# The gate convolution's last tap on VectorE, and the last low part of q and k ahead of the scans

## What was changed

TensorE adds taps 0 to 5 of the gate convolution, 12 products in a chunk. For tap 6, VectorE reads G[h] and the shifted input, multiplies by the tap's weight, adds and writes G[h] back (`last_tap`); the gate's tanh waits for that through a new semaphore, gate_full. VectorE builds 12 diagonals instead of 14. `residue(3)` stands ahead of `scan` in VectorE's list and `high(3)` ahead of `tanh_gate(1)` in ScalarE's. TensorE's gate products are divided anew between the other pieces.

```diff
--- before.py
+++ after.py
+PE_TAPS = TAPS - 1
...
-        diag = m.sb("diag", [P, DH, TAPS, P])
+        diag = m.sb("diag", [P, DH, PE_TAPS, P])
...
             def tanh_gate(h):
                 def work(c, b):
-                    act.wait_ge(s["gate_conv"], c * DH + (h + 1))
+                    act.wait_ge(s["gate_full"], c * DH + (h + 1))
                     ge(act, s["gated"], DH * (c - 1))
                     act.activation(tanh_g[:, b, h], G[h][:, :], ACT.Tanh, bias=bias[:, 0, h:h + 1], scale=0.5)\
                        .then_inc(s["tanh_g"], 1)
...
-            pipeline((tanh_gate(1), -1), (high(3), -3), (deviation2, -2), (v_out(0), -3), (apply2, -2), (v_out(1), -3),
+            pipeline((high(3), -3), (tanh_gate(1), -1), (deviation2, -2), (v_out(0), -3), (apply2, -2), (v_out(1), -3),
...
                 for h in range(DH):
-                    for k in range(TAPS):
+                    for k in range(PE_TAPS):
                         dve.tensor_scalar(diag[:, h, k], ident[:, :], taps[:, 0, h, k:k + 1], None, ALU.mult)\
                            .then_inc(s["diag_done"], 1)
...
+            def last_tap(h):
+                def work(c, b):
+                    dve.wait_ge(s["gate_conv"], c * DH + (h + 1))
+                    dve.scalar_tensor_tensor(G[h][:, :], uT[:, h, ds(c * CHUNK + PE_TAPS, CHUNK)],
+                                             taps[:, 0, h, PE_TAPS:TAPS], G[h][:, :], ALU.mult, ALU.add)\
+                       .then_inc(s["gate_full"], 1)
+                return work
...
-            pipeline((moments2, -2), (scan, -1), (residue(3), -3), (scale2, -2), (taps_of(0, 1, 2), 0), (stats0, 3),
+            pipeline((moments2, -2), (last_tap(1), -1), (residue(3), -3), (scan, -1), (scale2, -2), (taps_of(0, 1, 2), 0), (stats0, 3),
                      (branch, -1), (moments, -1), (variance, -1), (taps_of(3), 0), (scale, -1), (residue(0), -2),
-                     (taps_of(4), 0), (residue(1), -2), (scale0, 3), (diagonals, 2), (bias_rows, 1), (taps_of(5), 0),
+                     (taps_of(4), 0), (last_tap(0), 0), (residue(1), -2), (scale0, 3), (diagonals, 2), (bias_rows, 1), (taps_of(5), 0),
                      (residue(2), -2), (taps_of(6), 0))
...
-                        pe.wait_ge(s["diag_done"], DH * TAPS)
+                        pe.wait_ge(s["diag_done"], DH * PE_TAPS)
...
-                        h, k = divmod(n, TAPS)
+                        h, k = divmod(n, PE_TAPS)
...
-                                       start=(k == 0), stop=(k == TAPS - 1))
-                        if k == TAPS - 1:
+                                       start=(k == 0), stop=(k == PE_TAPS - 1))
+                        if k == PE_TAPS - 1:
                             mm.then_inc(s["gate_conv"], 1)
...
-            pipeline((gate_taps(0, 1), 0), (qk(3), -3), (gate_taps(1, 3), 0), (values(0), -3), (gate_taps(3, 5), 0),
-                     (turn1, 2), (values(1), -3), (gate_taps(5, 7), 0), (project, -1), (turn2, -2),
-                     (gate_taps(7, 9), 0), (qk(0), -2), (gate_taps(9, 11), 0), (qk(1), -2), (gate_taps(11, 13), 0),
-                     (qk(2), -2), (gate_taps(13, 14), 0))
+            pipeline((gate_taps(0, 1), 0), (qk(3), -3), (gate_taps(1, 2), 0), (values(0), -3), (gate_taps(2, 4), 0),
+                     (turn1, 2), (values(1), -3), (gate_taps(4, 6), 0), (project, -1), (turn2, -2),
+                     (gate_taps(6, 8), 0), (qk(0), -2), (gate_taps(8, 10), 0), (qk(1), -2), (gate_taps(10, 11), 0),
+                     (qk(2), -2), (gate_taps(11, 12), 0))
```

More of the change, by code:

```diff
@@ L198, in front_phase @@
             "passed x_even x_odd ident0 ident1 exp_done diag_done ones ob_part ob_done st0 mv0 var0 sd0 rs0 us_done tr1 "
-            "ut_done gate_conv tap tanh_g tanh_c gated scan proj y ssq z stz mvz a1 sdz a2 r x1 stx mvx "
+            "ut_done gate_conv gate_full tap tanh_g tanh_c gated scan proj y ssq z stz mvz a1 sdz a2 r x1 stx mvx "
             "a3 sdx a4 u2 tr2 u2T qk v hi low vt blank").split()}
```

## The program it belongs to

```python
u = layernorm(x)
gate = sigmoid(depthwise_conv1d(u.T, gate_w, gate_b))      # 7 taps for each of the 256 channels
cand = tanh(depthwise_conv1d(u.T, cand_w, cand_b))         # 7 taps
h = decay_scan(gate * cand, exp(log_decay))                # along the 4,096 rows
y = h.T @ out_w.T + out_b + u
x1 = x + layernorm(y * rsqrt(mean(y * y) + eps) * norm_w)
u2 = layernorm(x1)
q, k, v = split(u2 @ w_qkv)                                # then attention, top-2 of 8 experts, two layernorms
```

## The kernel as it stood

| | |
|---|---|
| time, median of 3 runs | 2389.55 us (2388.85 to 2392.59) |
| the profiled execution's own time | 2391.43 us |
| its span in the profile | 2389.7 us |
| TensorE busy with products | 2102.3 us (88%) |
| VectorE busy | 1840.7 us (77%) |
| ScalarE busy | 1494.1 us (63%) |
| GpSimd busy | 606.2 us (25%) |

### One profiled run, no edit

How to read it: one execution, slowest core, us unless ns; L and a number is a source line. 1 busy time by engine, 2 the same in 40 slices (tenths; PEclk the granted TensorE clock), 3 DMA queues, 4 the chain that set the end, 5 groups by cost and what they waited for, 6 DMA issues and landing times. The chain is left out here.

```text
span 2389.7 us, 50214 instructions
## 1 busy us (share of the span) xinstructions
PE 2102.3 (88%) x19023; PEld 925.4 (39%) x19024; DVE 1840.7 (77%) x2536; ACT 1494.1 (63%) x2105; POOL 606.2 (25%) x738
## 2 busy tenths in 40 slices
PE   7999789999999999999999999999886599999940
PEld 3554422222222222222222222222343498999830
DVE  8877567888889889989999999998775544444446
ACT  5655446676777777777778877788665233333337
POOL 1000023265442343232210000000045333333311
PEclk9999868998999999999999999999887699999975
DMA  3127322335233123211210000002153711111145
GB/s 100 63 81 161 117 39 81 88 125 153 78 119 88 66 84 77 79 65 66 56 61 31 30 18 31 29 4 74 57 178 97 276 50 49 49 49 46 39 154 74
DMA packets 98583, 189.86 MB, mean 79 GB/s; under 512 B 11665, under 2 KB 66580, under 8 KB 96208
## 3 DMA queue, kind: packets, MB, share of 16 engines
q1 hardware_dynamic: 70048, 90.18, 14.1%
q0 software_dynamic: 28336, 96.93, 12.5%
HBM read 86.22 MB, written 100.52 MB: 78 GB/s over the span
## 5 line engine op out<-in xcount | busy, mean ns | idle before, releaser
L1131 ACT ACTIVATE k_raw<-a_R 128x1024 f32<-128x1024 f32 (+3 forms) x1152 | 1090.5, 954 | 401.5 <-PE a_R L1422 374.7
L1194 DVE TENSOR_REDUCE a_mx<-a_R 128x2 f32<-128x1024 f32 (+1 forms) x1024 | 1188.2, 1204 | 116.2 <-PE a_R L1438 60.0
L1467 PE MATMUL a_O<-k_raw 128*17 128x256 f32 (+4 forms) x8960 | 698.0, 384 | 26.9 <-ACT k_raw L1131 17.7
L1438 PE MATMUL a_R<-k_raw,k_ring 48*128 48x512 f16 (+3 forms) x2304 | 437.6, 377 | 54.2 <-DVE a_mx L1194 12.7
L1422 PE MATMUL a_R<-k_ring,k_raw 49*128 49x512 f16 (+3 forms) x2304 | 439.7, 378 | 23.3 <-DVE a_mx L1194 17.0
L1031 POOL TENSOR_SCALAR_AFFINE_SELECT k_raw<-k_raw 128x256 f32<-128x256 f32 x256 | 104.3, 407 | 1029.2 <-ACT k_raw L1131 1027.3
L1422 PEld LDWEIGHTS a_R<-k_ring,k_raw 49*128 49x128 f16 x2304 | 111.5, 93 | 494.0 <-issue 245.0
L1668 ACT ACTIVATE k_ring<-e_H,k_tri 128x256 f32<-128x256 f32 (+1 forms) x312 | 125.0, 452 | 254.5 <-PE e_H L1722 254.2
L1467 PEld LDWEIGHTS a_O<-k_raw 128*17 128x17 f32 x8960 | 152.2, 96 | 292.6 <-issue 229.6
L1438 PEld LDWEIGHTS a_R<-k_raw,k_ring 48*128 48x128 f16 x2304 | 112.1, 94 | 244.7 <-ACT k_raw L1131 160.7
L1722 PE MATMUL e_H<-e_xT,k_raw 128*128 128x256 f16 (+1 forms) x1872 | 201.9, 264 | 1.6 <-issue 1.5
(11 more groups left out here) (239 smaller groups left out, 1591.7 us busy)
## 6 DMA issues: line engine op xcount, KB each, us to landing
places_d<-k_h POOLq DMA_DIRECT2D x45, 780.0 KB, 6.6
k_h<-in_w POOLq DMA_DIRECT2D x16, 1024.0 KB, 6.2
wt_d<-a_parts POOLq DMA_DIRECT2D x16, 1024.0 KB, 4.4
k_raw<-wt_d SPq DMA_DIRECT2D x16, 1024.0 KB, 14.9
e_x<-places_d SPq DMA_DIRECT2D x32, 260.0 KB, 2.8
qk_d<-k_ring SPq DMA_DIRECT2D x8, 1024.0 KB, 4.5
k_ring<-qk_d SPq DMA_DIRECT2D x48, 128.0 KB, 5.4
k_raw<-qk_d SPq DMA_DIRECT2D x48, 128.0 KB, 8.9
```

What stands on the lines that cost most here:

```text
L1131: act.activation(Pt[:, n % P_SLOTS, :, c0:], R[:, 2 * slot:2 * slot + 2, c0:], ACT.Exp, scale=HD ** -0.5 / (QK_SCALE * QK_SCALE)).then_inc ...
L1194: dve.tensor_reduce(row.rearrange("p (b a t) -> p b a t", b=2, a=2)[:, :, pr, t], R[:, 2 * slot:2 * slot + 2, 0:width], AX.X, ALU.max).the ...
L1438: mm = pe.matmul(R[:, 2 * slot + b, at:at + width], queries(q)[rows, pair, t * P:(t + 1) * P], Kt[rows, kk, pair, 0:width], start=True, st ...
L1467: mm = pe.matmul(O[h * VW:h * VW + HD + 1, cols], V[:, kk * TPC + j, g * GROUP + h, :], Pt[:, (2 * step + h // 2) % P_SLOTS, h % 2, cols], ...
```

## Timing with the edit

The kernel now needs 0.71% less time.

| | before | after |
|---|---|---|
| time, median | 2389.2 us (2386.42 to 2392.59, 4 runs) | 2373.56 us (2371.21 to 2375.03, 4 runs) |
| ratio after to before | | 0.9929, 95% interval 0.9916 to 0.9941 |
| the profiled execution's own time, and its span | 2391.43 us, 2389.7 us | 2375.03 us, 2373.3 us |
| TensorE, VectorE, ScalarE busy | 2102.3, 1840.7, 1494.1 us | 2090.2, 1849.2, 1494.3 us |
| first product of attention starts at | 286.38 us | 268.23 us |

The change brought 15.6 us, 0.7%. It lies in the front: attention starts 18.15 us earlier, and the untouched rest took 1.8 us longer in this pair of profiles. In the six profiles of this study the rest took between 2103.3 and 2110.1 us with the same code, so that a difference of some microseconds between two single spans says nothing; the starts in the front say more.

The account below looks back on a forecast made before the run. TensorE was taken to pace the front, with VectorE becoming tighter after the change. Gains of 14 and 4 us, less 1 us in each of the first two iterations, made 16 us; less 2 us for stalls: 2375.5 us, range 2368 to 2384.

Parts of the forecast that it names:

- the wait of TensorE before the second values product: In a full front iteration, TensorE waits 1.85 us for the last low part; the new order should remove most of it.
- the taps taken from TensorE: In the front, 16 of 112 gate taps leave TensorE, two an iteration, saving about 1.8 us an iteration.
- 2 us taken off for stalls: Deduction of 2 us from the front's summed gain of 16 us, for stalls of the tighter coupling.
- TensorE is relieved of about 1.8 us an iteration, and of most of the wait.: In the front, fewer taps and less waiting save TensorE at most 3.6 us an iteration, from 31.30 down to 27.7 us.
- The scan was just in time: In VectorE's list the scan ends 1.4 us later, still just in time for the output product.
- VectorE pays 0.69 us for each operation, 1.4 us an iteration.: In the front, VectorE gains two 128x512 operations with PSUM an iteration, 0.69 us each by the nearest one.
- VectorE becomes the tighter engine at 28.0 us of load, and full iterations take 28.3 us.: In full front iterations, VectorE's load rises from 26.6 to 28.0 us; they take about 28.3 us, 3 us less.
- The five middle iterations give 2.5 to 3 us each, 14 us.: The front's five middle iterations each shorten by 2.5 to 3 us, 14 us in sum.
- The last iteration gives 4 us, the first two lose 1 us each.: In the front, the last iteration gains about 4 us; the first two, with VectorE already busy, lose 1 us each.
- The way to the other side: VectorE's low parts and scans already order iterations; TensorE's savings become waiting, 1.4 us in 8 chunks, 2400 us; slower: 0.05.

## Afterwards

### Why the prediction was right, and where its steps were not

The prediction was 2375.5 us (2368 to 2384), and 2373.56 us were measured, 15.6 us under the time before. The main cause is one of the two that it named: the wait of TensorE before the second values product (1.85 us in a full iteration), which stood there because VectorE made the last low part of q and k only after the scans. The prediction gave that wait and the taps taken from TensorE about equal shares (1.85 and 1.8 us an iteration), and the shares came out otherwise. With the order alone changed and all seven taps left on TensorE, the kernel took 2377.8 us, 13.5 us less than its kernel before, and TensorE was busy for 29.18 of 29.18 us of a full iteration. The last tap on VectorE brings the rest, about 2 us: attention starts at 268.23 us with both parts and at 270.35 us with the order alone. It gains 1.7 us in each of the two iterations without the first transposes (28.30 us with the order alone, 26.62 us with both) and gives 1.2 us back at the end of the front (37.50 and 38.71 us to attention); the full ones are no shorter for it (29.18 and 29.39 us). The medians differ by 4.2 us, but the intervals of the two ratios overlap, so only the traces carry this figure. And the tap brings it only together with the order: alone, with the old order, it made the kernel 11.8 us slower (2403.09 us).

That the total came so close is in part luck: the iterations together gave 20.9 us where the sum had 16 us, with 2 us taken off for stalls, and the end of the front and the rest of the program, for which no loss was forecast, took some of it back.

Step by step:

- **TensorE is relieved of about 1.8 us an iteration, and of most of the wait.** The first held: 16 taps fewer took 14.1 us off its gate products, 0.88 us each. The second held in the iterations without the first transposes, where no wait is left. In the full ones 1.04 to 1.11 us of 1.85 to 1.99 us stayed, and a new wait of 0.31 to 0.38 us for the gate's tanh came. The scan was just in time, as forecast: the output products at 90.96, 120.35 and 149.74 us did not wait for it.
- **VectorE pays 0.69 us for each operation, 1.4 us an iteration.** The price was 0.75 us (748 ns), as much as the same operation within SBUF (743 ns). The Trainium skill, page "VectorE: DVE Perf Modes", section "Why PSUM operands drop a tier", says that a float32 operand in PSUM holds VectorE to one element a cycle; the trace agrees in so far as PSUM as source and target cost nothing over SBUF here, since two float32 tensors run no faster from SBUF. What was paid was mostly less than 1.4 us: without the two operations (the gate then has six of its seven taps) the first full iteration was 1.43 us shorter, the second and third 0.63 to 0.64 us, and those without transposes at most 0.04 us.
- **VectorE becomes the tighter engine at 28.0 us of load, and full iterations take 28.3 us.** This step failed. A full iteration took 29.39 us, and VectorE was busy for 26.46 us of it. Its load was overrated by 1.5 us: without the tap it is 25.1 us (its busy time in a full iteration of the kernel with the order alone changed), not 26.6 us. The busy share that was read comes mostly from the first full iteration (63.53 to 94.83 us, VectorE busy for 26.56 us), in which VectorE caught up with TensorE: it began the statistics of the first layernorm 1.13 us after the output product at its start (64.66 us) and 0.05 us before the one at its end (94.78 us). More than that, the limit was not a load at all but a loop through two engines: VectorE waits 2.14 us for ScalarE's high part of the third of the four q and k products, which stands behind a table load of 1.28 us, a tanh and four layernorm operations of 2.06 us. With the high part moved ahead of these four operations a full iteration took 27.46 us and the kernel 2366.57 us. The wait was in the trace of before as well (2.15 us), and after it VectorE worked without a recorded gap up to the low part that TensorE's wait of 1.85 us ended with; the first two rows below show both ends. What it cost there no run measured. With the order alone changed it was as long (2.14 us) and cost nothing, since TensorE was busy throughout.
- **The five middle iterations give 2.5 to 3 us each, 14 us.** They gave 15.3 us (156.69 us together before, 141.39 us after): 1.9 and 2.0 us in two full ones, 3.7 us in the one between them, whose 33.12 us before held a stretch of slower TensorE clock, and 3.8 us in each of the two without transposes, where VectorE has no first statistics to make and TensorE alone sets the length. A smaller gain in one kind and a larger in the other made up the forecast sum.
- **The last iteration gives 4 us, the first two lose 1 us each.** The last gave 3.68 us. The first two gave 1.67 and 0.28 us instead of losing 2 us. In the first of them TensorE is at work almost without a break from its first gate product on (one wait of 0.23 us), so its two taps fewer came through nearly in full; in the second its wait for the gate's tanh grew from 4.01 to 5.53 us and took them back.
- **Nothing was forecast for the end of the front, and it lost 2.8 us** (35.93 to 38.71 us from the last output product to attention). TensorE had waited 3.20 and 1.58 us, and then its clock was at half for 6.5 us; the last rows below show it. From the last output product to the q and k products behind it (257.26 us before, 239.47 us after) 3.1 us more went by, and 0.4 us was won back later. This is why 18.15 us and not 20.9 us had been gained when attention started.
- **The way to the other side**, saved time of TensorE turning into waiting for VectorE's chain of low parts and scans, at 2400 us, is what the tap does without the order. The wait grew from 1.85 to 4.57 us, by all of the 1.72 us taken from TensorE and about 1 us more, and the clock fell behind it (a product of 3.54 us instead of 1.99 us): 2403.09 us. It did not come about here because the order was changed with it.

VectorE in a full iteration of the kernel before, at its wait for the third high part and at the low part that ends TensorE's wait (no row between the two has a wait):

```profile
81.54 0.69 DVE L552 SCALAR_TENSOR_TENSOR k_ring<-f_Q,k_ring 128x512 f16<-128x512 f32 x1 [2.15 <-ACT k_ring L372]
...
90.47 0.67 DVE L552 SCALAR_TENSOR_TENSOR k_ring<-f_Q,k_ring 128x512 f16<-128x512 f32 x1
```

The clock at the end of the front (the third number from the end of a row is the granted clock, as a share of full): first two stretches of the kernel before, around its slow iteration and around its last values product, then two of the changed kernel, up to the last output product and within it.

```profile
125.00:128.00 3.00, 3.00 (x6) 1.07 (x4) 2.85 (x10) 1.57 (x3) 0.00 (x0) 0.63 1.03 341
247.00:250.40 3.40, 3.40 (x8) 2.53 (x8) 0.19 (x2) 2.08 (x4) 0.00 (x0) 0.54 0.74 247
```

```profile
222.80:229.50 6.70, 1.99 (x8) 1.44 (x8) 6.52 (x16) 2.96 (x5) 0.00 (x0) 1.00 0.68 232
231.10:237.60 6.50, 6.50 (x15) 3.95 (x15) 0.69 (x1) 1.26 (x3) 0.00 (x0) 0.50 0.45 166
```

The kernel before met the lower level as well (0.63 and 0.54 of full, over 3.0 and 3.4 us), but the changed one stayed at it (0.50) for 6.5 us.

### What to carry to other kernels

In a pipeline of in-order lists, first find what the limiting engine waits for, and move the short operation that ends this wait ahead of the long ones that nobody needs so soon: two swaps brought 13.5 us here, and work moved from the limiting engine to the one that it waits for cost 11.8 us without them. When the limit is to move to another engine, don't take that engine's busy time as the new length: follow the list of the engine that feeds it too, and look for waits that are harmless while another engine sets the pace but will lie on the new loop (VectorE's 2.14 us cost nothing while TensorE was busy throughout, and about 1.9 us an iteration once it was not). Compare iterations of one kind with each other; a sum that comes out right can be made of two that are off in opposite ways.

### What the runs showed of the hardware

- TensorE's clock: in the kernel with the tap moved and the old order, the waits before the second values product were 3.58 to 4.85 us in the five middle iterations, and the product took 3.39 to 3.78 us; behind one of 4.57 us the granted clock was 0.54 of full over 3.4 us. In the kernel before, with waits of 1.85 to 1.99 us, the same product took 1.99 us in four iterations of five and 2.63 us in one (the row below), with a clock of 0.63 from 125 to 128 us. Another iteration had the same wait of 1.99 us and lost nothing. In the changed kernel's last iteration the product behind a wait of 3.20 us still took 1.99 us, and the clock was at half only behind the next wait, of 1.58 us. A wait can so cost twice, once for itself and once in the products behind it.

```profile
122.61 2.63 PE L634 MATMUL f_Q<-f_wqkv,f_u2T 128*128 128x256 f32 x8 [1.99 <-DVE k_ring L552]
```

- A switch of ScalarE's tables cost its own length here and nothing else: the load starts 0.02 us after the operation before it, takes 1.28 us, and the tanh starts 0.02 us after its end. The Trainium skill, page "ScalarE activation tables: per-element evaluation and per-set limits", section "What a function is on this engine", puts two functions in different sets one load of 1283 ns apart; the trace agrees.
